# Mixture-of-experts layer: routing weights travel with the gathered rows, and experts add onto token rows by accumulating scatters

## The chip, the core and the metric

The kernel runs on one core of a Trainium2 chip. The metric is the device time of one launch in microseconds (us); the runs of the kernel before are summed up by their median.

## What is computed

Two transformer layers over 2048 tokens of width 512, all in float32 except the second attention's queries and keys. Layer 0 is attention and a mixture of 64 experts, of which each token uses 8; layer 1 is attention and a dense ternary feed-forward. The part that the change touches is the mixture of experts and what stands on both sides of it:

```python
# x: (2048, 512) after attention, residual and layer norm
logits = x @ router_weight.T                      # (2048, 64)
probs = softmax(logits)
topw, topi = top_k(probs, 8)
topw = topw / sum(topw, axis=-1)
# each expert takes at most CAPACITY = 256 tokens, in order; a token beyond is dropped
pos = (cumulative count of the expert so far) - 1
xe = zeros((64, 256, 512)).at[flat_e, pos].set(x_rep, mode='drop')
g, u = split(einsum('ech,ehf->ecf', xe, gate_up_proj))       # 2 x 192 columns
ye = einsum('eci,eih->ech', silu(g) * u, down_proj)
y = sum over k of topw[k] * ye[flat_e[k], pos[k]]  (0 where dropped)
x2 = layernorm(x + y)                              # then Wq, Wk, Wv of layer 1
```

## The kernel before

The program is six stages that run one after the other, with a barrier of all engines between them: `attention0`, `route`, `experts`, `combine`, `attention1`, `finish`. Tiles in the profile are named after the stage: `rt_` is route, `ex_` experts, `cb_` combine. Every engine has its instructions written out in its own order; the waits are semaphores that the code sets by hand. P = 128 is the number of partitions, NT = 16 the number of token tiles of 128 rows, E = 64 experts, CAP = 256 slots an expert.

**route** works in 8 rounds of two token tiles, and each engine has its own loop over rounds `r`. TensorE multiplies the attention output of a tile with Wo (`project`, 8 instructions a tile, tile `ps_o`), transposes the normed tile (`turn`), multiplies it with the router's weights (`logits`), counts the tokens each expert has so far (`count`), and adds up one-hot products that become the table of tokens for each slot (`slots`). VectorE adds the residual and takes the moments (`moments`), finishes the norm's scale (`scales`), takes the top 8 of 64 logits (`choose`), and turns ranks into slots (`places`, of which the tiles `hit`, `valued`, `found`, `at`, `one_hot` are parts). In a round TensorE runs count(r-2), turn of the tiles of round r-1, project of the tiles of round r, logits(r-1), slots(r-3); VectorE runs moments(r), places(r-2), scales(r), choose(r-1). moments(r) waits for project of round r; count(r-2) waits for choose(r-2). The normed rows go to HBM as `x1` (in the profile `mid_x`). The weights and the slot of each of a token's eight choices stay in SBUF as `w_all` and `slot_all`.

**experts** loops over 64 experts through the helper `pipeline(engine, stages, tiles, lag)`: a pair `(k, part)` runs part `e` in step `e + k`. GpSimd gathers an expert's 256 rows from `x1` with two indirect DMAs (tile `xe`), TensorE transposes them (`turn`, step e), multiplies with gate and up weights (`up`, step e + 1, 24 instructions of 256 columns) and with the down weights (`down`, step e + 2); VectorE makes the gated product, ScalarE copies the result from PSUM to the tile `y` (`out`, two instructions), and SP's queue stores `y` to its place in `expert_out`, [64 x 256, 512] in HBM. Weights are loaded by SP's queue one expert ahead. The tiles `xe`, `y`, `ps_g` and the weights have two buffers, `ps_t` and `ps_y` one.

**combine** loops over the 16 token tiles with the same helper. For each tile GpSimd issues eight indirect DMAs, one for each of a token's choices, which gather rows of `expert_out` into `part` (two buffers); VectorE adds them to the row of x1 in eight multiply-adds (L1839), makes the norm and writes `x2`; TensorE transposes it, multiplies with Wv (`values`) and, when four tiles are there, with Wq and Wk (`products`, three items of four tiles each, `ps_ab`); ScalarE adds biases, GpSimd and VectorE rotate (`times_sin`, `rotate`). Ahead of the first tile stand the loads of Wv and of the last layer's weights and the quantising of the latter (`quantise`, L1818 to L1829), in which VectorE and TensorE wait for each other.

## Time and profile before

| what | value |
|---|---|
| median of 3 runs | 2933.77 us (2931.12 to 2937.31) |
| profiled execution | 2928.58 us, of which the span of instructions is 2926.8 us |
| TensorE busy | 85% of the span |
| VectorE busy | 63% |
| GpSimd busy | 54% |
| ScalarE busy | 40% |
| bytes read from / written to HBM | 209.66 / 73.92 MB |

The span runs from the first to the last instruction; the profiled execution's own time lies 1.8 us over it and 5.2 us (0.2%) under the median of the runs. Shares of busy time are averages over six stages of different kinds; what an edit is worth has to be read from its stage. "PEclk" in a row is the granted clock of TensorE as a share of full speed; "DMA share" is the mean busy share of the core's 16 DMA engines.

### The profile page before, as it was taken

To read this page: it belongs to the slowest core of one execution; us is meant where nothing else is said; L and a number is where in the kernel's file an instruction comes from. 1 tells how busy PE (TensorE), PEld (TensorE's weight loads), DVE (VectorE), ACT (ScalarE), POOL (GpSimd) and SP (SyncE) were. 2 spreads that over 40 slices of the span, in tenths; PEclk is the share of its full clock that TensorE was granted. 3 is DMA by queue.
4 is the path that set the end of the run, shared out by engine and by line. 5 is a ranking of instruction groups with operands and counts; after the bars stand their busy time and mean duration, and the time that the engine had idled before them with its cause. 6 is when DMAs were issued, how large, how long until landed. Compare 5 with 4: busy or idle time off the path is not lost. (4 is left out here: it accounts for less than half of the span.)

```text
span 2926.8 us, 42485 instructions
## 1 busy us (share of the span) xinstructions
PE 2479.0 (85%) x16082; PEld 1282.6 (44%) x16082; DVE 1843.3 (63%) x2675; ACT 1175.6 (40%) x1541; POOL 1581.7 (54%) x709
## 2 busy tenths in 40 slices
PE   8899999999999998555799999992455588888888
PEld 3344444444444443234677777771232122222234
DVE  5777776667767671157444444444785878787557
ACT  1105555555555556122233333330111256566633
POOL 1008898898989898310222222215774458537733
PEclk9999999999999999777899999995677789999999
DMA  6513444434335335320588888875763000000022
GB/s 220 188 56 73 91 94 109 108 84 120 87 84 111 85 76 109 117 65 30 180 261 252 259 255 256 259 221 186 236 186 98 24 19 9 20 12 8 9 94 90
DMA packets 165146, 354.21 MB, mean 121 GB/s; under 512 B 18304, under 2 KB 71168, under 8 KB 155520
## 3 DMA queue, kind: packets, MB, share of 16 engines
q1 hardware_dynamic: 133488, 210.49, 22.2%
q0 software_dynamic: 31504, 141.58, 19.9%
q8 instruction: 107, 1.75, 0.3%
q14 instruction: 47, 0.39, 0.0%
HBM read 209.66 MB, written 73.92 MB: 97 GB/s over the span
## 5 line engine op out<-in xcount | busy, mean ns | idle before, releaser
L677 DVE TENSOR_REDUCE at_top<-at_pair 128x2 f32<-128x1024 f32 x512 | 622.4, 1221 | 269.7 <-PE at_pair L511 269.6
L369 POOL TENSOR_TENSOR at_acc<-at_acc,at_prob 128x2048 f32<-128x2048 f32 x155 | 720.5, 4649 | 100.0 <-DMA at_prob<-at_prob 70.1
L615 ACT ACTIVATE at_prob<-at_pair 128x1024 f32<-128x1024 f32 x512 | 522.8, 1025 | 490.6 <-PE at_pair L533 470.3
L533 PE MATMUL at_pair<-at_q,at_k 64*128 64x512 f32 x2048 | 417.1, 487 | 0.0
L1005 DVE TENSOR_REDUCE at_top<-at_pair 128x2 f32<-128x1024 f32 (+3 forms) x320 | 329.9, 1060 | 110.9 <-PE at_pair L895 57.8
L981 ACT ACTIVATE at_prob<-at_pair 128x1024 f32<-128x1024 f32 (+3 forms) x320 | 280.8, 896 | 212.7 <-PE at_pair L882 112.1
L1543 POOL DMA_INDIRECT ex_xe<-mid_x,ex_at x128 | 148.3, 1159 | 391.7 <-DVE ex_at L1644 369.3
L511 PE MATMUL at_pair<-at_k,at_q 64*128 64x512 f32 x2048 | 342.1, 416 | 12.5 <-issue 9.0
L1571 PE MATMUL ex_ps_g<-ex_xeT,ex_gu 128*128 128x256 f32 x1536 | 343.3, 380 | 0.0
L1571 PEld LDWEIGHTS ex_ps_g<-ex_xeT,ex_gu 128*128 128x128 f32 x1536 | 288.5, 191 | 36.1
L547 PE MATMUL at_ps_v<-at_prob,v 128*32 128x512 f32 x2048 | 274.5, 608 | 2.4 <-ACT at_both L621 2.4
L511 PEld LDWEIGHTS at_pair<-at_k,at_q 64*128 64x128 f32 x2048 | 174.9, 185 | 134.6 <-ACT at_prob L615 79.5
L813 POOL TENSOR_TENSOR at_acc<-at_acc,at_prob 128x2048 f32<-128x2048 f32 x48 | 217.6, 4532 | 26.3 <-ACT at_prob L981 21.3
L530 PE MATMUL at_pair<-at_shift,at_ones 64*128 64x512 bf16 x1024 | 200.3, 388 | 18.4 <-DVE at_neg L694 11.6
L533 PEld LDWEIGHTS at_pair<-at_q,at_k 64*128 64x128 f32 x2048 | 201.1, 193 | 12.9
L1783 POOL DMA_INDIRECT cb_part<-mid_expert_out,cb_at x128 | 146.5, 1144 | 75.5 <-issue 47.1
L530 PEld LDWEIGHTS at_pair<-at_shift,at_ones 64*128 64x128 bf16 x1024 | 49.1, 93 | 312.7 <-issue 234.6
L895 PE MATMUL at_pair<-at_k,at_q 64*128 64x512 bf16 (+3 forms) x640 | 118.2, 373 | 61.0 <-DVE at_q L773 21.1
L931 PE MATMUL at_ps_v<-at_prob,v 128*32 128x512 f32 (+3 forms) x1280 | 155.7, 559 | 4.3 <-ACT at_raw L988 4.3
L1631 DVE TENSOR_TENSOR ex_hid<-ex_silu,ex_ps_g 128x256 f32<-128x256 f32 x64 | 27.0, 422 | 204.8 <-ACT ex_silu L1596 204.8
L366 POOL TENSOR_TENSOR at_acc<-at_prob 128x2048 f32<-128x2048 f32 x16 | 73.3, 4582 | 152.1 <-ACT at_prob L615 151.9
L917 PE MATMUL at_pair<-at_q,at_k 64*128 64x512 bf16 (+3 forms) x640 | 116.0, 364 | 30.8 <-DVE at_top L1005 23.1
(239 smaller groups left out, 3329.6 us busy)
## 6 DMA issues: line engine op xcount, KB each, us to landing
at_prob<-at_prob POOLq DMA_DIRECT2D x65, 1024.0 KB, 7.4
ex_gu<-in_gate_up SPq DMA_DIRECT2D x64, 768.0 KB, 5.2
mid_expert_out<-ex_y SPq DMA_DIRECT2D x64, 512.0 KB, 3.4
mid_qk<-at_k SPq DMA_DIRECT2D x64, 256.0 KB
ex_dn<-in_down SPq DMA_DIRECT2D x64, 256.0 KB, 5.5
at_k<-mid_qk SPq DMA_DIRECT2D x8, 1024.0 KB, 8.5
at_q<-mid_qk SPq DMA_DIRECT2D x32, 256.0 KB, 5.9
at_q<-mid_qk SPq DMA_DIRECT2D x128, 64.0 KB, 5.5
```

The source lines that it names most:

```text
L369: pool.tensor_tensor(acc[u % 2][:], acc[u % 2][:], prob[s % NP][:], ALU.add).then_inc(pool_done, 1)
L511: mm = pe.matmul(bank("top", n)[:, r, :], q[u % 3][p][o][at, j * P:(j + 1) * P], k[g % 2][p][at, part * QC:(part + 1) * QC], start=(o == 0 ...
L530: pe.matmul(to[:, r, :], ones2[at, :], shift[u % 2][p][at, :], start=True, stop=False)
L533: mm = pe.matmul(to[:, r, :], k[g % 2][p][at, kt * P:(kt + 1) * P], q[u % 3][p][o][at, :], start=False, stop=(o == 1))
L547: mm = pe.matmul(ps_v[h * D:(h + 1) * D, :], v_sb[:, kt, d:d + D], prob[s % NP][:, h, :], start=(s == first), stop=(s == last), skip_group ...
L615: act.activation(prob[s % NP][:, 2 * p:2 * p + 2, :], bank("score", 2 * s + p)[:], ACT.Exp, scale=D ** -0.5).then_inc(exp_done, 1)
L677: dve.reduce_max(top[u % 2][:, 2 * p:2 * p + 2, j, part], bank("top", n)[:], AX).then_inc(top_done, 1)
L813: pool.tensor_tensor(acc[u % 2][:], acc[u % 2][:], prob[s % NP][:], ALU.add).then_inc(pool_done, 1)
L931: mm = pe.matmul(ps_v[h * D:(h + 1) * D, lo:], v_sb[:, kt, g * D:(g + 1) * D], prob[s % NP][:, h, lo:], start=(s == first), stop=(s == las ...
L981: act.activation(prob[s % NP][:, 2 * p:2 * p + 2, lo:], bank("score", 2 * s + p)[:, :, lo:], ACT.Exp).then_inc(exp_done, 1)
L1005: dve.reduce_max(top[u % 2][:, 2 * p:2 * p + 2, j, part], bank("top", n)[:, :, 0:plan.keys(n)], AX).then_inc(top_done, 1)
L1571: mm = pe.matmul(ps_g[b][:, n, :], gu[b][:, k, lo:hi], xeT[b][:, k, :], start=(k == 0), stop=(k == HC - 1))
```

## The change

- **route**: beside `x1` each tile is stored a second time, as the first value of `x2sum` [2048 + 256, 512], the residual onto which the experts will add. `x1` gets 64 more columns: a token's weight for every expert, zero where it isn't chosen (new helper `weights`, new ScalarE instructions on all 64 logits, `store_weights`). What made `slot_all` and `w_all` is gone. Two loops are written in another order: TensorE's round begins with `project` in place of ending with it, and VectorE's has `scales` and `choose` ahead of `places`. The table of tokens is float32 and names a spare row (2048 and up) for a slot without a token.
- **experts**: gathered rows are 576 columns wide (2304 bytes, before 2048). VectorE copies the expert's weight for each slot out of them (`shares`) and ScalarE scales by it while it evacuates PSUM (`out`). The store on SP's queue is gone; GpSimd issues two indirect DMAs an expert that add the 256 rows of `y` onto the rows of `x2sum` in HBM (`scatter`). As two experts can hit the same row, `scatter(e)` first waits until both DMAs of `scatter(e-1)` have landed. A buffer of `y`, and of the indices `to`, is free when POOL has seen the landing of the scatter that used it (`landed`).
- **combine**: the eight gathers and the eight multiply-adds of a tile are gone; SP's queue loads one row a token from `x2sum` into `z` (four buffers), and VectorE norms it (`normed`). The loads of Wv and of the last layer's weights come after the first loads of `z`, and `quantise` is spread over steps 5 to 7.

The core of the diff:

```diff
-                    sp.dma_start(t["x1"][n * P:(n + 1) * P, :], x1[n % 4][:]).then_inc(x1_out[n % 4], 16)
+                    sp.dma_start(t["x1"][n * P:(n + 1) * P, 0:H], x1[n % 4][:]).then_inc(x1_out[n % 4], 16)
+                    sp.dma_start(t["x2sum"][n * P:(n + 1) * P, :], x1[n % 4][:]).then_inc(x1_out[n % 4], 16)
+
+                def store_weights(r):
+                    sp.wait_ge(weight_ready, PAIR * (r + 1))
+                    sp.dma_start(t["x1"][PAIR * r * P:PAIR * (r + 1) * P, H:H + E].rearrange("(i p) e -> p i e", p=P),
+                                 weight[r % 2][:]).then_inc(weight_out[r % 2], 16)
...
                 for r in range(1, NR + 3):
+                    if r < NR:
+                        project(2 * r)
+                        project(2 * r + 1)
                     if 0 <= r - 2 < NR:
                         count(r - 2)
                     if r - 1 < NR:
                         turn(2 * r - 2)
                         turn(2 * r - 1)
-                    if r < NR:
-                        project(2 * r)
-                        project(2 * r + 1)
-                    if r - 1 < NR:
                         logits(r - 1)
...
+                        act.activation(dense[:, i, :], logit[r % 2][:, i, :], ACT.Exp, bias=nbest[r % 2][:, i:i + 1]).then_inc(dense_ready, 1)
...
-                    dve.wait_ge(expo_ready, 2 * r + 2)
-                    v = c.mark(dve.reciprocal(rtotal[:], total[b][:]))
-                    w = c.mark(dve.scalar_tensor_tensor(slot[:], by_k, float(CAP), at[:], ALU.mult, ALU.add))
-                    dve.wait_ge(step, v)
-                    v = c.mark(dve.tensor_tensor(weight[:], expo[b][:], rtotal[:].unsqueeze(2).to_broadcast([P, PAIR, TOPK]), ALU.mult))
-                    dve.wait_ge(step, w)
-                    c.mark(dve.tensor_scalar(slot_all[:, 2 * r:2 * r + 2, :].rearrange("p i k -> p (i k)"), slot[:], SLOTS - 1.0, None, ALU.min))
-                    dve.wait_ge(step, v)
-                    done(dve.scalar_tensor_tensor(w_all[:, 2 * r:2 * r + 2, :].rearrange("p i k -> p (i k)"), at[:], float(CAP),
-                                                  weight[:].rearrange("p i k -> p (i k)"), ALU.is_lt, ALU.mult))
+
+                def weights(r):
+                    b = r % 2
+                    dve.wait_ge(expo_ready, PAIR * (r + 1))
+                    done(dve.reciprocal(rtotal[:], total[b][:]))
+                    dve.wait_ge(dense_ready, PAIR * (r + 1))
+                    if r >= 2:
+                        dve.wait_ge(weight_out[b], 16 * (r // 2))
+                    for i in range(PAIR):
+                        dve.scalar_tensor_tensor(weight[b][:, i, :], dense[:, i, :], rtotal[:, i:i + 1], chosen[:, 2 * r + i, :],
+                                                 ALU.mult, ALU.mult).then_inc(weight_ready, 1)
 
                 dve.wait_ge(const, NCONST)
                 for r in range(NR + 2):
                     if r < NR:
                         moments(r)
-                    if r >= 2:
-                        places(r - 2)
-                    if r < NR:
                         scales(r)
                     if 1 <= r <= NR:
                         choose(r - 1)
+                    if r >= 2:
+                        weights(r - 2)
+                        places(r - 2)
...
+                    done(dve.scalar_tensor_tensor(token_of[:, :, h], unused[:], spare[:, h:h + 1], rows_of[:, h, :], ALU.mult, ALU.add))
...
-                def store(e, b):
-                    sp.wait_ge(y_ready, e * CT + CT + 2)
-                    sp.dma_start(t["expert_out"].rearrange("(e c p) h -> e p c h", p=P, c=CT)[ds(e, 1), :, :, :].rearrange("e p c h -> (e p) c h"),
-                                 y[b][:]).then_inc(y_out[b], 16)
-
-                for b in range(2):
-                    sp.sem_inc(y_out[b], 16)
-                pipeline(sp, [(0, load_gu), (1, load_dn), (2, store)], E, 2)
-                for b in range(2):
-                    sp.wait_ge(y_out[b], 16 * (E // 2 + 1))
+                pipeline(sp, [(0, load_gu), (1, load_dn)], E, 2)
 
             @block.gpsimd
             def _(pool):
                 make_identity(pool, ident, const)
+                pool.sem_inc(landed, 2)
+                pool.sem_inc(share_ready, 2)
 
                 def gather(e, b):
 
                     pool.wait_ge(at_ready, e + 1)
+                    pool.wait_ge(share_ready, e + 1)
                     pool.sem_inc(at_seen, 1)
                     for c in range(CT):
                         pool.indirect_dma_start(xe[b][:, c, :], None, t["x1"], bass.IndirectOffsetOnAxis(ap=at[b][:, c:c + 1], axis=0),
                                                 bounds_check=S - 1, oob_is_err=False).then_inc(xe_in[b], 16)
 
-                pipeline(pool, [(0, gather)], E, 2)
+                def scatter(e, b):
+
+
+                    if not isinstance(e, int) or e >= 1:
+                        pool.wait_ge(y_out[1 - b], visits(e, b) * (16 * CT) + 16 * CT * b)
+                        pool.sem_inc(landed, 1)
+                    pool.wait_ge(to_ready, e + 1)
+                    pool.wait_ge(y_ready, e * CT + CT + 2)
+                    pool.sem_inc(to_seen, 1)
+                    for c in range(CT):
+                        pool.indirect_dma_start(t["x2sum"], bass.IndirectOffsetOnAxis(ap=to[b][:, c:c + 1], axis=0), y[b][:, c, :], None,
+                                                compute_op=ALU.add).then_inc(y_out[b], 16)
+
+                pipeline(pool, [(0, gather), (4, scatter)], E, 6)
+                for b in range(2):
+                    pool.wait_ge(y_out[b], 16 * CT * (E // 2))
...
-                    act.wait_ge(y_out[b], visits(e, b) * 16 + 16)
+                    act.wait_ge(landed, e + 1)
+                    act.wait_ge(share_ready, e + 3)
+                    act.sem_inc(share_seen, 1)
                     for c in range(CT):
-                        act.activation(y[b][:, c, :], ps_y[:, c, :], ACT.Copy).then_inc(y_ready, 1)
+                        act.activation(y[b][:, c, :], ps_y[:, c, :], ACT.Identity, scale=share[:, ds(e * CT + c, 1)]).then_inc(y_ready, 1)
...
+                def targets(e, b):
+
+                    dve.wait_ge(landed, e + 1)
+                    dve.tensor_copy(to[b][:], tokens[:, ds(e * CT, CT)]).then_inc(to_ready, 1)
...
+                def shares(e, b):
+
+                    dve.wait_ge(t_full, e + 3)
+                    dve.tensor_copy(share[:, ds(e * CT, CT)].unsqueeze(2), xe[b][:, :, ds(H + e, 1)]).then_inc(share_ready, 1)
+
+                pipeline(dve, [(0, turn), (0, shares), (0, next_indices), (2, split_weights), (1, product), (2, targets)], E, 2)
...
                 def load(n, b):
-                    b %= 2
-                    sp.wait_ge(part_used, n + 1)
-                    sp.dma_start(x1[b][:], token_tile(t["x1"], n)).then_inc(x1_in[b], 16)
+                    sp.wait_ge(z_used, n + 1)
+                    sp.dma_start(z[b][:], token_tile(t["x2sum"], n)).then_inc(z_in[b], 16)
+                    if isinstance(n, int) and n == 2:
+                        sp.dma_start(wv[:], t["wv1"].rearrange("(c p) o -> p c o", p=P)).then_inc(w_in, 16)
+                        sp.dma_start(bv[:], t["bv1"].partition_broadcast(P)).then_inc(w_in, 16)
...
+                    if isinstance(n, int) and n == 4:
+                        sp.dma_start(wf[:].rearrange("p (c o) -> p c o", c=HC), t["wffn"].rearrange("(c p) o -> p c o", p=P)).then_inc(wf_in, 16)
...
-                pipeline(sp, [(3, store), (1, load), (8, store_item)], NT, LAG, 4)
+                pipeline(sp, [(0, load), (3, store), (8, store_item)], NT, LAG, 4)
...
-                def gather(n, b):
-                    b %= 2
-                    pool.wait_ge(part_used, n + 1)
-                    pool.wait_ge(at_ready, n + 1)
-                    pool.sem_inc(at_seen, 1)
-                    for k in range(TOPK):
-                        pool.indirect_dma_start(part[b][:, k, :], None, t["expert_out"], bass.IndirectOffsetOnAxis(ap=at[b][:, k:k + 1], axis=0),
-                                                bounds_check=SLOTS - 1, oob_is_err=False).then_inc(part_in[b], 16)
...
-                    for k in range(TOPK):
-                        last = x1[b][:] if k == 0 else z[:]
-                        dve.wait_ge(sum_step, c.mark(dve.scalar_tensor_tensor(z[:], part[b][:, k, :], wt[b][:, k:k + 1], last, ALU.mult, ALU.add)))
-                    dve.sem_inc(part_used, 1)
...
+                def normed(n, b):
+                    dve.wait_ge(z_in[b], (n // 4 if isinstance(n, int) else (n - b) // 4) * 16 + 16)
+                    dve.wait_ge(x2_out[b % 2], visits(n, b % 2) * 16 + 16)
+                    norm.on_vector(dve, z[b][:], n)
+                    dve.tensor_scalar(x2[b % 2][:], z[b][:], norm.mv[:, 0:1], norm.rstd[:], ALU.subtract, ALU.mult).then_inc(x2_ready, 1)
                     dve.wait_ge(x2_ready, n + 1)
+                    dve.sem_inc(z_used, 1)
...
-                pipeline(dve, [(4, values), (8, rotate), (2, sums), (0, indices)], NT, LAG, 4)
+                pipeline(dve, [(2, normed), (4, values), (8, rotate), (0, quantise)], NT, LAG, 4)
...
-                pipeline(pe, [(3, turn), (3, values), (6, products)], NT, LAG, 4)
+                pipeline(pe, [(0, quantise), (3, turn), (3, values), (6, products)], NT, LAG, 4)
...
-    "x1": ([S, H], F32),
-    "expert_out": ([SLOTS, H], F32),
+    "x1": ([S, H + E], F32),
+    "x2sum": ([S + CAP, H], F32),
```

Where instructions come to stand:

VectorE in `route`, one round of the steady state (from `moments` on; `rt_hit` to `rt_one_hot` are `places`, `rt_guess` to `rt_offset` are `scales`, `rt_logit` to `rt_indexf` are `choose`):

```order
-L1396 TENSOR_SCALAR rt_var<-rt_mv 128x2
-L1428 TENSOR_TENSOR rt_hit<-rt_expert,rt_indexf 128x1024
...
-L1442 TENSOR_SCALAR rt_one_hot<-rt_place,rt_at 128x256 x16
...
-L1400 RECIPROCAL rt_guess<-rt_root 128x2
...
-L1421 TENSOR_TENSOR rt_chosen<-rt_rest,rt_logit 128x128
...
+L1420 TENSOR_SCALAR rt_var<-rt_mv 128x2
+L1424 RECIPROCAL rt_guess<-rt_root 128x2
...
+L1445 TENSOR_TENSOR rt_chosen<-rt_rest,rt_logit 128x128
...
+L1452 TENSOR_TENSOR rt_hit<-rt_expert,rt_indexf 128x1024
...
+L1466 TENSOR_SCALAR rt_one_hot<-rt_place,rt_at 128x256 x16
```

`places` has moved behind `scales` and `choose`, so that what TensorE's `turn` and `count` wait for comes first.

GpSimd's loop in `experts` (its body is two experts; `ex_y` is the scaled result, `ex_to` the rows it goes to):

```order
-L1543 DMA ex_xe<-mid_x,ex_at 128x512 x2
-L1540 REGISTER_ALU
-L1543 DMA ex_xe<-mid_x,ex_at 128x512 x2
+L1566 DMA ex_xe<-mid_x,ex_at 128x576 x2
...
+L1579 DMA mid_x2sum<-ex_y,ex_to 2304x512 x2
+L1562 REGISTER_ALU
+L1566 DMA ex_xe<-mid_x,ex_at 128x576 x2
...
+L1579 DMA mid_x2sum<-ex_y,ex_to 2304x512 x2
```

Between the gathers of two experts there now stand the two scatters of an expert four steps earlier, with their wait for the landing of the pair before.

VectorE in `combine`, the first tile (the rows of the norm between the two pieces are the same in both):

```order
-L1809 COPY cb_wt<-w_all 128x8
-L1810 COPY cb_at<-slot_all 128x8
-L1818 TENSOR_REDUCE cb_mass<-cb_xT_all 128x1
...
-L1839 SCALAR_TENSOR_TENSOR cb_z<-cb_part,cb_wt,cb_x 128x512
-L1839 SCALAR_TENSOR_TENSOR cb_z<-cb_part,cb_wt,cb_z 128x512 x7
...
+L1869 TENSOR_SCALAR cb_x<-cb_z,cb_norm_mv,cb_norm_rstd 128x512
```

The quantising and the eight multiply-adds no longer stand ahead of the first norm.

## Rows read from the trace of the kernel before

**Rows 1.** Busy time by stretch: route, experts, combine (engines, granted clock, DMA share, GB/s).

```profile
1196.40:1402.30 205.90, 120.05 (x712) 80.31 (x712) 111.00 (x428) 46.47 (x86) 21.75 (x25) 0.76 0.21 69
1402.30:1984.30 582.00, 562.34 (x2560) 445.31 (x2560) 272.69 (x514) 192.82 (x385) 148.79 (x130) 0.98 0.79 245
1984.30:2273.70 289.40, 131.97 (x362) 72.87 (x362) 192.09 (x352) 38.37 (x73) 178.53 (x143) 0.68 0.56 177
```

**Rows 2.** Timeline of route, VectorE: start us, duration, line (idle before).

```profile
1292.48 0.69 DVE L1387 TENSOR_TENSOR rt_z<-rt_ps_o,rt_xb 128x512 f32<-128x512 f32 x1 [2.69 <-PE rt_ps_o L1277]
...
1294.76 1.22 DVE L1428 TENSOR_TENSOR rt_hit<-rt_expert,rt_indexf 128x1024 bf16<-128x1024 f32 x1
...
1303.07 0.17 DVE L1400 RECIPROCAL rt_guess<-rt_root 128x2 f32<-128x2 f32 x1
...
1305.82 0.17 DVE L1423 CAST rt_indexf<-rt_index 128x16 f32<-128x16 uint32 x1
...
1316.62 0.69 DVE L1387 TENSOR_TENSOR rt_z<-rt_ps_o,rt_xb 128x512 f32<-128x512 f32 x1 [2.69 <-PE rt_ps_o L1277]
```

**Rows 3.** The same round on TensorE.

```profile
1306.75 1.95 PE L1285 MATMUL rt_ps_t<-rt_ident,rt_x 128*128 128x128 f32 x8
1308.49 8.09 PE L1277 MATMUL rt_ps_o<-rt_wo,rt_ct 128*128 128x512 f32 x16
...
1318.15 1.95 PE L1313 MATMUL rt_ps_s<-rt_valued,rt_one_hot 128*128 128x128 bf16 x32
```

**Rows 4.** Timeline of experts: an index copy on VectorE, gathers on GpSimd.

```profile
1704.45 0.17 DVE L1644 COPY ex_at<-token_of 128x2 uint32 x1
...
1705.49 1.31 POOL L1543 DMA_INDIRECT ex_xe<-mid_x,ex_at  x1 [6.00 <-DVE ex_at L1644]
...
1707.11 1.01 POOL L1543 DMA_INDIRECT ex_xe<-mid_x,ex_at  x1 [0.30 <-issue]
...
1714.18 1.38 POOL L1543 DMA_INDIRECT ex_xe<-mid_x,ex_at  x1 [6.07 <-DVE ex_at L1644]
```

**Rows 5.** The same experts: evacuation on ScalarE, store on SP's queue.

```profile
1711.01 1.08 ACT L1608 ACTIVATE ex_y<-ex_ps_y 128x512 f32<-128x512 f32 x2 [1.85 <-PE ex_ps_y L1584]
...
1712.26 0.41 SPq L1525 DMA_DIRECT2D mid_expert_out<-ex_y  x1
```

**Rows 6.** DMA of 1450 to 1950 us, in experts: queue, packets, MB, share of 16 engines.

```profile
q1 hardware_dynamic: 58705, 97.76, 61.5%
q0 software_dynamic: 9193, 30.10, 20.7%
```

**Rows 7.** DMA of 300 to 1000 us, in attention0, where q0 holds accumulating DMAs alone.

```profile
q0 software_dynamic: 6480, 47.19, 33.8%
...
at_prob<-at_prob POOLq DMA_DIRECT2D x45, 1024.0 KB, 7.5
```

**Rows 8.** Tile ex_xe in experts: gathers from issue to landing.

```profile
DMA to landing us min/median/max: 3.8/5.9/7.2
```

**Rows 9.** Tile cb_part: combine's gathers from issue to landing.

```profile
DMA to landing us min/median/max: 3.4/4.1/10.3
```

**Rows 10.** Timeline of combine, VectorE: the norm of one late tile.

```profile
2219.92 0.69 DVE L1089 BATCH_NORM_STATS2 cb_norm_stats<-cb_z 128x6 f32<-128x512 f32 x1 [0.15 <-DVE cb_z L1839]
...
2222.15 0.57 DVE L1843 TENSOR_SCALAR cb_x<-cb_z,cb_norm_mv,cb_norm_rstd 128x512 f32<-128x512 f32 x1
```

**Rows 11.** Groups of combine: busy us, mean ns, idle before.

```profile
L1783 POOL DMA_INDIRECT cb_part<-mid_expert_out,cb_at x128 | 146.5, 1144 | 75.5 <-issue 47.1 <-DVE cb_at L1810 27.1 <-DVEq L1840 0.9
L1839 DVE SCALAR_TENSOR_TENSOR cb_z<-cb_part,cb_wt,cb_z 128x512 f32<-128x512 f32 x112 | 84.2, 752 | 4.0
```

**Rows 12.** Timeline of combine, TensorE: the last tile's values and the last three items.

```profile
2241.66 2.07 PE L1897 MATMUL cb_ps_v<-cb_wv,cb_x2T 128*128 128x128 f32 x8 [1.17 <-ACT cb_xT_all L1925]
2243.53 15.07 PE L1910 MATMUL cb_ps_ab<-cb_xT_all,cb_wq 128*128 128x512 f32 x32
2258.43 3.60 PE L1910 MATMUL cb_ps_ab<-cb_xT_all,cb_wk 128*128 128x512 f32 x8
```

More of the change, by code:

```diff
@@ L1146, in make_identity, with route @@
                        pattern=[[-1, P]], channel_multiplier=1).then_inc(sem, 1)
-def route(nc, t, w_all, slot_all, token_of):
+def route(nc, t, token_of):
     NR = NT // 2
@@ L1488, in experts @@
         at = [ph.sb(f"at{b}", [P, CT], U32) for b in range(2)]
-        xe = [ph.sb(f"xe{b}", [P, CT, H]) for b in range(2)]
+        to = [ph.sb(f"to{b}", [P, CT], U32) for b in range(2)]
+        xe = [ph.sb(f"xe{b}", [P, CT, H + E]) for b in range(2)]
+        share = ph.sb("share", [P, E * CT])
         xeT = [ph.sb(f"xeT{b}", [P, HC, CAP]) for b in range(2)]
@@ L1831, in sums @@
[L1831 to L1843 removed]
+                quanted = Count(quant)
@@ L1877, in _, with quantise @@
                 pe.wait_ge(const, 3)
[L1878 to L1884 removed]
+                def quantise(n, b):
+                    if not isinstance(n, int):
+                        return
+                    if n == 6:
+                        pe.wait_ge(quant, 1)
+                        pe.matmul(ps_w[:], ones[:], mass[:], start=True, stop=True).then_inc(quant_mm, 1)
+                    if n == 7:
+                        pe.wait_ge(quant, QUANT_OPS)
+                        for c in range(HC):
+                            mm = pe.matmul(ps_r[:], beta_row[:, c, :], f32(last["wt"][:, c, :]), start=(c == 0), stop=(c == HC - 1))
+                        mm.then_inc(quant_mm, 1)
                 def turn(n, b):
@@ L1893, in values @@
                 def values(n, b):
+                    if isinstance(n, int) and n == 0:
+                        pe.wait_ge(w_in, 32)
                     pe.wait_ge(t_read, 2 * n + 4)
@@ L2188, in build @@
                 (("wo", [P, HC, H], F32), ("wt", [P, HC, H], F32R), ("bo", [P, H], F32), ("gamma", [P, H], F32), ("row", [P, H], F32))}
-        route(nc, t, w_all, slot_all, token_of)
+        route(nc, t, token_of)
         recycle(nc)
         experts(nc, t, token_of)
-        combine(nc, t, w_all, slot_all, v1, last)
+        combine(nc, t, v1, last)
         attention1(nc, t, v1)
```

149 lines of the change are left out of this document (69 added, 80 removed).

## The prediction

> **What bounds the kernel now.** I read first the busy time by stretch, because six stages follow each other behind barriers and a mean over them says nothing [rows 1]. The reader is to see three different stages. In experts TensorE is busy 562 of 582 us at a granted clock of 0.98: that stage is paced by TensorE. In route no engine is full (TensorE 120 and VectorE 111 of 206 us, clock 0.76): a chain of waits sets it. In combine VectorE (192) and GpSimd (179 of 289 us) carry the load and TensorE waits at clock 0.68. Then the timelines. In route the second `z` of a round starts at 1292.48 and the next round's at 1316.62, so a round takes 24.14 us; inside it VectorE does places from 1294.8 to 1303.1, then scales and choose to 1306.0 [rows 2], and only then TensorE can count and turn, and after that it projects for 8.1 us [rows 3], for which VectorE's next round waits. So 14.2 us of VectorE and about 10 us of TensorE stand one behind the other. In experts two gathers start 8.69 us apart (1705.49 and 1714.18) [rows 4]: the period of one expert.
>
> **Route: a shorter chain.** With project first on TensorE and places last on VectorE the two run side by side. VectorE's work in a round: moments 3.0 (0.6 for the first `z`, 2.4 for the rest), places 8.3, scales and choose 2.9 [rows 2]. Four small operations of 0.15 us or so leave, two of 64 columns come, and the square root of ScalarE, hidden behind places before, is now waited for (0.4, an estimate): about 15. TensorE's: turn 1.95, project 8.09, logits 1.9, slots 1.95, count 0.8 (1305.99 to 1306.75) [rows 2, 3], sum 14.7. I take 15.3 a round, and 17 for the first full one, in which logits come late. Five steps from round 2 to round 7: before 5 x 24.14 = 121, now 17 + 4 x 15.3 = 78, that is -43; ahead of round 2 one project no longer stands in the chain, -8. **-51**, taken as -50. Bounds: 17 a round gives -44, 14.2 gives -58. Covered are: the second store of each tile and the weights' store (SP's queue; DMA share 0.21 [rows 1]), four more short ScalarE instructions a round (ScalarE is busy 46 of 206 us), the memset of 1024 columns on GpSimd, which lies beside the first loads. The last table costs four more operations on the path, about 1 us.
>
> **Experts: what the scatter costs.** On TensorE nothing changes; the scale in ScalarE's evacuation takes the place of a copy in an instruction of the same size (0.54 us) [rows 5] and ScalarE has two thirds of its time free [rows 1]. Two copies of 2 columns on VectorE (0.17 each) are covered too. The question is the scatter's own loop: scatter(e) waits until both DMAs of scatter(e-1) have landed. Its links: GpSimd's start after the wait, 0.9 (from the end of VectorE's index copy, 1704.62, to the gather at 1705.49 [rows 4]); from the start of the first indirect DMA to the start of the second 1.6 (1705.49 to 1707.11) [rows 4]; from issue to landing of the second. For the last, gathers of the same bytes take 5.9 in the busy experts stage [rows 8] and 4.1 in combine [rows 9]. An accumulate reads its target too. From attention0: 47.19 MB in 33.8% of 700 us, 45 DMAs, is 5.26 us of all 16 engines for 1 MB [rows 7], 200 GB/s. Gathers in experts move 30.10 MB in 20.7% of 500 us, 291 GB/s, and SP's queue 97.76 MB in 61.5%, 318 GB/s [rows 6]. So 512 KB of stores, 1.65 us of the engines, becomes 2.63 us of accumulation, and each half lands about 0.5 later: 5.9 + 0.5 = 6.4. Loop: 0.9 + 1.6 + 6.4 = **8.9 us against 8.69**. With the calmer landing of 4.1 (+ 0.5) it is 7.1, and nothing is felt; with 7.2, the longest gather [rows 8], and 2 us for read and write one behind the other in HBM, 11.7 (0.9 + 1.6 + 7.2 + 2).
>
> The DMA engines themselves: now 82.2% of 8.69 us are 7.14 us an expert [rows 6]; less 1.65, plus 2.63, plus an eighth more on 1.8 us of gathers (0.22) gives 8.34, 96% of the period. That leaves no slack, so landings will lie above the middle. A rule speaks against the change here. The Trainium skill, "Collectives: The Full Stack", section on the bandwidth ceiling, says that a reduce reads two sources on one ring and runs at about half the rate of a copy. By it the scatter would need 3.3 us, the engines 9.0 us an expert, and the stage would be bound by them at +0.3 x 64 = 20 us, a case that lies within what I take below. The row of attention0 shows a factor of 1.6 rather than 2 against SP's queue, with pieces of 8 KB in place of 2.
>
> I take a period of 9.2: 64 x 0.5 = **+33**. GpSimd has room: two gathers 2.6, two scatters 2.6 to 3, two starts of 0.9, sum 7.4 of 8.69. The gathers are issued later by about one scatter pair, at 1715.8 in the frame of [rows 5] (`y` is ready at 1712.1, scatter issued to 1715.8), and are needed a period and more after that; landed by 1724, needed at 1728. At the end of the stage the last `y` waits for the scatter before it, then start and issue (2.5 to the second's start) and a landing of 4.6, 7 us, in place of one store that needs 1.7 of data and lands within 3 (an estimate): **+5**. Should the loop decide, the waits climb from `landed` to ScalarE's `out`, from there through `ps_y` to TensorE's `down`.
>
> **Combine: a new bound.** Away go 128 multiply-adds of 0.75 us (96 us of VectorE), 128 indirect DMAs of 1.14 plus 0.3 us between them (185 us of GpSimd) [rows 11]. What is left on VectorE for a tile: norm 2.8 (2219.92 to 2222.72) [rows 10], values and, in three steps of four, the rotation (3.1 together, an estimate from their sizes); under 6. TensorE is longer: an item of Wq is 16 instructions, 7.5 us (15.07 for two), Wk 3.6, values 2.07 [rows 12], transposes 1. Between an item's end and the next values ScalarE adds the bias and copies the transposes twice; 1.17 of that is seen as TensorE's wait without a bias [rows 12], with it I estimate 2.6, and with values at the full clock (1.6) 4.2 us. A group of four tiles: 2 x (7.5 + 4.2) + (3.6 + 4.2) + 4.2 = 35 us. Ahead of the first item: load of `z` 5, four norms with the table load of ScalarE 14, turn and values 3: 22 to 25. In the first group the quantising's 8 instructions on TensorE (7) and a wait for its weights (5) come in. Then two groups of 35 and the last of 30 to the end of the rotations, as the last three items now (2243.5 to 2273.7 [rows 12, 1]). Sum: 24 + 35 + 12 + 70 + 30 = 171, and 5 for TensorE's low clock at the start: **176 against 289, -113**. Bounds: 155 (items overlap the copies) and 205 (all items of the first two groups at the low clock, 6.8 us more each for four and half for two).
>
> attention1 and finish are untouched. Sum: -50 + 33 + 5 - 113 = -125, made against the span of 2926.8: 2802. The profiled execution lies 1.8 over its span and 5 under the median, so for the median 2934 - 125 = **2809**.
>
> **The rivals.**
> 1. *The scatter is hidden.* With landings of 4.6 us (combine's 4.1 [rows 9] and 0.5) the loop is 7.1 and experts keep 8.69. For it: the accumulating 1 MB of attention0 lands in 7.5 with 5.3 of data [rows 7], so its fixed part is near 2. Against: DMA share at 96%. Time 2809 - 33 = 2776. The Trainium skill, "DMA: Bandwidth & Descriptors", section on the anatomy of a DMA, gives about 2.0 us plus bytes at 436 GB/s: 2.6 us for a half, a loop of 5.1, and so this case; the trace's 5.9 for gathers says that this holds for a quiet chip at most.
> 2. *The loop is long.* Read-modify-write in HBM and contention bring it to 10.5: 64 x 1.8 = +116, time 2892.
> 3. *Accumulating rows of 2 KB cost far more than their bytes* (the other side). The price known is for packets of 8 KB (6480 packets for 45 DMAs [rows 7], 144 each, of which I take 128 for data), 0.66 us each (5.26 x 16 / 128). If a packet cost that whatever its size, 256 rows would take 10.5 us of the engines and an expert 16.2: 64 x 7.5 = +480, 3250. It decides from a period of 8.69 + 158/64 = 11.2 on, where the gains (163 less the tail's 5) are eaten: that is 5.5 us of engines for one expert's scatter, or a landing of 8.6. Against: nothing says that packets don't follow each other closely.
> 4. *Combine stays slow.* TensorE gets the low clock (0.68 now [rows 1]) through most of it, an item 13.7 in place of 7: +60, 2870. Against: it would be busy four fifths of the time, and in experts, where it is, the clock is 0.98.
>
> That the change does nothing is no case: 281 us of work leave two engines that carry combine.
>
> **How the numbers follow.** Forecast 0.45, rival 1 0.22, rival 2 0.13, rival 3 and all else over the break-even 0.11, rival 4 0.09. Range 2740 to 2900: rival 1 with route and combine at their better bounds (-8, -21) is 2747, rival 2 is 2892; what is left out is rival 3 and the outer edges, near 0.2. A difference of 0.2%, 6 us, is what this kernel's measurement can tell: faster 0.88, same 0.01, slower 0.11.
>
> **What would show it.** Right: a round of route (one `z` pair to the next) near 15 us, the stage near 155; two first gathers of experts 9.0 to 9.5 apart, GpSimd waiting before its scatter for a landing of the one before, TensorE below full in the stage; combine near 176 with TensorE's items one behind the other and VectorE waiting for them. Wrong: a period of 8.69, or over 10; DMA share near 1.0 with landings of 10 us; combine over 205.

## The result, and the profile after

The changed kernel takes 2847.38 us (median of 4 runs, 2838.34 to 2852.91), the kernel before 2932.44 beside it: the ratio is 0.971, with a 95% interval of 0.9675 to 0.9746. The forecast was 2809 (2740 to 2900). The spans of the two profiled executions are 2926.8 and 2836.5 us: 90 us less, where 125 had been forecast (85 less by the medians). The profiled execution of the changed kernel is the fastest of its four runs, 9 us under their median, so that differences of stages made against it come out some 9 us smaller than those of the medians.

The same three stages after, by stretch (span, busy us of TensorE, its weight loads, VectorE, ScalarE and GpSimd, granted clock, DMA share, GB/s), against [rows 1]:

```profile
1195.00:1343.20 148.20, 108.81 (x712) 71.71 (x712) 114.94 (x416) 49.77 (x102) 23.12 (x27) 0.87 0.41 131
1343.20:1969.90 626.70, 571.32 (x2560) 443.01 (x2560) 288.09 (x642) 203.90 (x385) 354.77 (x258) 0.97 0.91 234
1969.90:2179.20 209.30, 128.04 (x362) 73.62 (x362) 78.93 (x192) 37.65 (x74) 32.71 (x16) 0.76 0.25 85
```

| | before | after | difference | forecast |
|---|---|---|---|---|
| route | 205.9 | 148.2 | -57.7 | -50 |
| experts | 582.0 | 626.7 | +44.7 | +38 |
| combine | 289.4 | 209.3 | -80.1 | -113 |
| attention0, and attention1 with finish | 1196.4 + 653.1 | 1195.0 + 657.3 | +2.8 | 0 |

Route and experts came near the terms; combine is 33 us over its own and outside the bound of 205 that I had given it, which was one of the signs named for a wrong forecast.

**Route.** VectorE's `z` and TensorE's `project` of two rounds, against [rows 2, 3]:

```profile
1258.03 1.28 DVE L1411 TENSOR_TENSOR rt_z<-rt_ps_o,rt_xb 128x512 f32<-128x512 f32 x2
...
1269.38 3.23 DVE L1466 TENSOR_SCALAR rt_one_hot<-rt_place,rt_at 128x256 bf16<-128x256 bf16 x16
1272.52 1.28 DVE L1411 TENSOR_TENSOR rt_z<-rt_ps_o,rt_xb 128x512 f32<-128x512 f32 x2
```

```profile
1259.97 7.09 PE L1299 MATMUL rt_ps_o<-rt_wo,rt_ct 128*128 128x512 f32 x16
1268.23 0.34 PE L1327 MATMUL rt_ps_c<-rt_chosen,rt_onesb 128*128 128x64 bf16 x6 [1.17 <-DVE rt_found L1461]
...
1268.67 1.07 PE L1307 MATMUL rt_ps_t<-rt_ident,rt_x 128*128 128x128 f32 x8
...
1274.45 7.08 PE L1299 MATMUL rt_ps_o<-rt_wo,rt_ct 128*128 128x512 f32 x16
```

A round is 14.5 us (1258.03 to 1272.52), both `z` come in one piece because project is done when VectorE gets there, and between `z` and the next `z` VectorE is idle for less than half a microsecond at a time: it is the bound. TensorE's clock rose as well (0.76 to 0.87), so that project takes 7.1 instead of 8.09 and turn 1.07 instead of 1.95.

**Experts.** GpSimd's queue of one expert, and below it TensorE at the same time:

```profile
1608.94 1.62 POOL L1579 DMA_INDIRECT mid_x2sum<-ex_y,ex_to  x1 [2.46 <-issue]
1610.87 1.57 POOL L1579 DMA_INDIRECT mid_x2sum<-ex_y,ex_to  x1 [0.31 <-issue]
1612.74 1.27 POOL L1566 DMA_INDIRECT ex_xe<-mid_x,ex_at  x1 [0.30 <-issue]
1614.32 1.05 POOL L1566 DMA_INDIRECT ex_xe<-mid_x,ex_at  x1 [0.31 <-issue]
1617.91 1.62 POOL L1579 DMA_INDIRECT mid_x2sum<-ex_y,ex_to  x1 [2.54 <-issue]
```

```profile
1609.89 1.09 PE L1600 MATMUL ex_ps_t<-ex_ident,ex_xe 128*128 128x128 f32 x8 [0.39 <-DMA ex_xe<-mid_x,ex_at]
```

The scatters of 1450 to 1850 us (tile x2sum): who waited for them, how often, and their landing; then all that TensorE waited for, and the DMA queues of that stretch, against [rows 6, 8]:

```profile
  POOL mid_x2sum L1579: 106.1, 39
...
DMA to landing us min/median/max: 4.9/6.3/8.0
```

```profile
PE ex_ps_t L1600 <- DMA ex_xe<-mid_x,ex_at: 19.6, 23, 2.7
```

```profile
q0 software_dynamic: 19182, 47.63, 54.6%
q1 hardware_dynamic: 32336, 50.73, 40.6%
```

The loop can be read off, as means over the 42 periods of that stretch, with the landings that the trace holds: from the start of an expert's first scatter DMA to that of its second 1.97 us, from there to the second's landing 6.23 (its median is 5.98; the 6.3 above is of both together), from that landing to the next scatter's start 1.12, together 9.32. 43 experts in 400 us are 9.30 us each. GpSimd's wait shows as "issue" in the timeline; the view of the tile puts 106.1 us of it down to the scatter before. TensorE's waits stand ahead of `turn`: the gather that it needs was issued behind the scatter pair.

**Combine.** One step between two items, in order of time, on TensorE, ScalarE and VectorE:

```profile
2052.30 9.05 PE L1944 MATMUL cb_ps_ab<-cb_xT_all,cb_wq 128*128 x16
2061.20 0.60 PE L1922 MATMUL cb_ps_t<-cb_ident,cb_x 128*128 128x128 f32 x4
2067.07 2.04 PE L1931 MATMUL cb_ps_v<-cb_wv,cb_x2T 128*128 128x128 f32 x8 [5.27 <-DVE v L1877]
2068.90 7.59 PE L1944 MATMUL cb_ps_ab<-cb_xT_all,cb_wq 128*128 x16
```

```profile
2061.47 1.27 ACT L1973 ACTIVATE cb_ab<-cb_ps_ab,cb_bq 128x512 f32<-128x512 f32 x2 [13.44 <-PE cb_ps_ab L1944]
2062.91 0.60 ACT L1958 ACTIVATE cb_x2T<-cb_ps_t 128x512 f32<-128x512 f32 x1 [0.17 <-ACT cb_ab L1973]
2063.41 0.59 ACT L1959 ACTIVATE cb_xT_all<-cb_ps_t 128x512 f32 x1
2063.88 0.30 ACT L1125 ACTIVATE cb_norm_root<-cb_norm_mv,cb_norm_eps 128x1 f32<-128x1 f32 x1
```

```profile
2064.21 0.16 DVE L1102 RECIPROCAL cb_norm_guess<-cb_norm_root 128x1 f32<-128x1 f32 x1 [10.18 <-ACT cb_norm_root L1125]
2064.41 0.99 DVE L1106 SCALAR_TENSOR_TENSOR cb_norm_fix<-cb_norm_guess,cb_norm_var 128x1 f32<-128x1 f32 x1
...
2065.82 0.55 DVE L1869 TENSOR_SCALAR cb_x<-cb_z,cb_norm_mv,cb_norm_rstd 128x512 f32<-128x512 f32 x1
2066.63 0.29 DVE L1877 TENSOR_TENSOR v<-cb_ps_v,cb_bv 128x128 f32 x1 [0.27 <-DVE cb_x L1869]
```

The reader is to see a relay over three engines: bias, two copies and root on ScalarE; the rest of the norm on VectorE; then the copy of the *last* tile's values out of `ps_v`; only then TensorE's next values. TensorE had finished those last values as its item began (2050.47 to 2052.51), but the copy is queued behind the norm. From the start of `turn` behind the one item to the start of the next lie 7.7 us (2061.20 to 2068.90); gaps below are counted in the same way.

### The profile page after: what moved, and what is told of

Same layout as the page of the kernel before. It is cut to its first block and busy times, and to the rows that moved or that the text cites. A ratio compares the mean times of both kernels' runs of the same rounds, so it can differ in the third digit from the quotient of the medians.

```text
span 2836.5 us, 42643 instructions
## 1 busy us (share of the span) xinstructions
PE 2476.9 (87%) x16082; PEld 1272.7 (45%) x16082; DVE 1749.0 (62%) x2631; ACT 1189.7 (42%) x1557; POOL 1643.3 (58%) x711
## 5 line engine op out<-in xcount | busy, mean ns | idle before, releaser
L1579 POOL DMA_INDIRECT mid_x2sum<-ex_y,ex_to x128 | 206.5, 1613 | 210.5 <-issue 167.1
```

The lines of the kernel that those rows point to most:

```text
L1579: pool.indirect_dma_start(t["x2sum"], bass.IndirectOffsetOnAxis(ap=to[b][:, c:c + 1], axis=0), y[b][:, c, :], None, compute_op=ALU.add).th ...
```

## The experiments

Stages of experiments are read as above; each is compared with the kernel before on the same chip (2934 to 2935 us).

**1. Combine, VectorE's `values` ahead of the norm.**

```diff
-                pipeline(dve, [(2, normed), (4, values), (8, rotate), (0, quantise)], NT, LAG, 4)
+                pipeline(dve, [(4, values), (2, normed), (8, rotate), (0, quantise)], NT, LAG, 4)
```

> Combine alone is changed: VectorE's values (the copy of TensorE's value product out of its buffer) stands ahead of the norm of the tile two further on. Theory A: combine is slower than forecast because of a ring: TensorE's item ends, ScalarE adds the bias (1.3 us), copies the transposes (1.1), takes the root (0.3), VectorE finishes the norm (2.2) and only then copies the values out (0.3), for which TensorE's next values wait; 7.6 us lie between two items where I forecast 4.2. With the copy first, norm and copy leave the ring: about 4.9 us between items, some 2.7 us less for each of about 12 tiles: combine about 209 - 32 = 177 us, time about 2816. Theory B: combine is slow because TensorE's granted clock is 0.75 there and the items themselves last long (8.5 us in place of 7.5); then the order on VectorE gives at most 5 us, 2842 or more.

Measured: 2802.12 us, ratio 0.9555 (0.9532 to 0.9579), 45 us under the changed kernel by the medians and 34 by the spans of the profiled executions (2802.7 and 2836.5); combine 173.4. Its stage, and TensorE in the same place:

```profile
1971.96:2145.40 173.44, 115.43 (x362) 63.27 (x362) 79.50 (x192) 38.02 (x73) 32.72 (x15) 0.81 0.31 102
...
2051.59 1.16 PE L1931 MATMUL cb_ps_v<-cb_wv,cb_x2T 128*128 128x128 f32 x8 [2.25 <-ACT cb_xT_all L1959]
2052.58 7.03 PE L1944 MATMUL cb_ps_ab<-cb_xT_all,cb_wq 128*128 x16
2059.45 0.60 PE L1922 MATMUL cb_ps_t<-cb_ident,cb_x 128*128 128x128 f32 x4
2062.29 1.16 PE L1931 MATMUL cb_ps_v<-cb_wv,cb_x2T 128*128 128x128 f32 x8 [2.24 <-ACT cb_xT_all L1959]
2063.29 5.29 PE L1944 MATMUL cb_ps_ab<-cb_xT_all,cb_wk 128*128 x8
```

3.8 us between items in place of 7.7, the wait is for ScalarE's copy. The items became shorter too: the nine items of the first three groups (two of Wq and one of Wk each) took 65.3 us together, and now 60.1, and the granted clock of the stage is 0.81 in place of 0.76. Which item is short differs between executions: the second Wq item of a group takes 7.03 us three times here, and 7.03, 8.73 and 8.73 in the second trace of this kernel (experiment 2), whose nine take 60.7. Theory A holds, though it forecast only 31 us for the whole, and what B took for the cause is in part a consequence.

**2. ScalarE's copies and root ahead of the bias as well.**

```diff
-                pipeline(act, [(7, add_bias), (3, turn), (2, lambda n, b: norm.on_scalar(act, n))], NT, LAG, 4)
+                pipeline(act, [(3, turn), (2, lambda n, b: norm.on_scalar(act, n)), (7, add_bias)], NT, LAG, 4)
```

> As the one before, and on ScalarE the copies of the transposes and the root stand ahead of the bias of the last item. Theory A: the bias (1.3 us and its 0.2 us of start) leaves the ring too: about 4 us between items, combine about 168 us, time about 2806, 8 to 16 us under the one before. Theory B: no more than 5 us under the changed kernel.

Combine took 161.9 us, with 2.8 us between items, but the kernel 2804.42, no less than the first. Both were run again, in five rounds:

> The kernel with VectorE's values first in combine once more, in five rounds beside the next one, because the stage got 11.5 us shorter by the second move (173.4 to 161.9) and the whole time did not. Theory S (the stages without a change drift between executions: attention0 and the last two stages were 5 us longer each in the profiled one): 2802 again.

> With ScalarE's copies ahead of the bias as well. Theory S: over five rounds some 8 to 12 us under the run beside it, 2790 to 2796. Theory G (what combine saves is given back later, by attention1 at a lower clock): within 3 us of the run beside it, and attention1 and finish again at 662 us against 657.

Measured: 2802.49 (2798.79 to 2805.41) and 2800.69 (2795.36 to 2803.56); ratios 0.9555 (0.9542 to 0.9568) and 0.9546 (0.9531 to 0.9561). Combine 173.6 and 156.7, its granted clock 0.80 and 0.87; attention1 with finish 653.6 and 662.8. The intervals overlap: the second move shortens its stage by 12 to 17 us, and no gain of the whole can be told. Theory S missed its number. G's numbers came (1.8 us, 662.8), but its cause is not shown: the last two stages took about 653, 657 or 663 us in all traces here with the same instructions, and 663 came in these two traces with this move and in those of experiments 4 and 7 too, which leave combine alone, while experiment 8, which has the move, shows 658. The granted clock of the first 50 us of attention1 is 0.63 in the two of 653 and 0.56 to 0.59 in the others. What chooses among them stays open.

**3. Experts, two scatter targets.** (Not in the lines below: the second tensor, and the stores of zeros into it in route.)

```diff
-                    if not isinstance(e, int) or e >= 1:
-                        pool.wait_ge(y_out[1 - b], visits(e, b) * (16 * CT) + 16 * CT * b)
-                        pool.sem_inc(landed, 1)
+                    if not isinstance(e, int) or e >= 2:
+                        pool.wait_ge(y_out[b], visits(e, b) * (16 * CT))
+                    pool.sem_inc(landed, 1)
...
-                        pool.indirect_dma_start(t["x2sum"], bass.IndirectOffsetOnAxis(ap=to[b][:, c:c + 1], axis=0), y[b][:, c, :], None,
+                        pool.indirect_dma_start(t["x2odd" if b else "x2sum"], bass.IndirectOffsetOnAxis(ap=to[b][:, c:c + 1], axis=0), y[b][:, c, :], None,
```

> Even experts add onto the token rows, odd ones onto a second tensor of zeros (nine stores of 512 KB more in route), so a scatter needs no longer wait for the landing of the one just before, only for the last but one. Combine reads the first tensor alone: the odd experts' share is left out. The same DMAs run in experts, byte for byte. Theory L, the landing loop sets the period (start 0.9, 1.94 between the two issue starts, landing 6.3, sum 9.1): without it TensorE paces again at 8.7 to 8.8 us, experts 590 to 597 in place of 627, time about 2815. Theory D, the 16 DMA engines set it (share 0.96 of 9.3 us are 8.9 us an expert): the period stays at 9.0 to 9.3, experts 610 or more, time 2832 or more, the DMA share 0.97 or over, landings longer than 6.3.

Measured: 2806.96 us, ratio 0.9577 (0.9554 to 0.96). Its experts stage, then all engines and the two queues from 1450 to 1850 us:

```profile
1347.80:1937.40 589.60, 561.43 (x2560) 444.40 (x2560) 285.96 (x642) 203.66 (x385) 341.14 (x259) 0.97 0.97 249
```

```profile
1450.00:1850.00 400.00, 400.00 (x1842) 317.40 (x1841) 205.32 (x461) 145.37 (x276) 245.29 (x185) 1.00 1.02 264
...
q0 software_dynamic: 20607, 51.26, 62.9%
q1 hardware_dynamic: 34593, 54.27, 39.1%
```

46 experts in 400 us are 8.70 each: TensorE's pace. Theory L holds. The two shares add up to 102%, gathers land in 6.6 in place of 4.9, and no TensorE wait is shown: the share is not what limited the stage. The scatters land in 5.9 (median), though more bytes move (264 GB/s in place of 246).

**4. Experts, a pause in the loop.**

```diff
                         pool.sem_inc(landed, 1)
+                    pool.memset(idle[:], 0.0).then_inc(idled, 1)
+                    pool.wait_ge(idled, e + 1)
```

> GpSimd fills a spare tile of 1024 columns (0.95 us, 1.05 with its wait) between the landing of the last scatter and the next one. The DMAs are untouched. Theory L: each period grows by what is put into the loop, 9.3 to about 10.3, less what shorter landings in calmer traffic give back (0.2 to 0.4): +40 to +60, time 2887 to 2907. Theory D: GpSimd has slack, the period grows by 0.3 at most: under +20, time under 2867.

Measured: 2878.04 us, ratio 0.9811 (0.9794 to 0.9827), +31; experts 662.2 us (+35.5), 41 experts in 400 us, 9.76 each. GpSimd's queue:

```profile
1613.62 0.95 POOL L1577 MEMSET ex_idle<- 128x1024 f32 x1 [1.05 <-DMA mid_x2sum<-ex_y,ex_to]
1615.50 1.64 POOL L1583 DMA_INDIRECT mid_x2sum<-ex_y,ex_to  x1 [0.93 <-DVE ex_to L1665]
```

Its scatters' landing, 1450 to 1850 us:

```profile
DMA to landing us min/median/max: 4.9/5.8/7.2
```

Below the range of L, above that of D: a delay in the loop reaches the end, but only half of it. From the landing of a scatter to the start of the next it is 2.02 us in the mean, where it was 1.12, so the pause put in 0.90; the second scatter's landing fell from 6.23 to 5.73 in the mean, more than the 0.2 to 0.4 that I had allowed. Together that is 0.40, and the period grew by 0.46. The loop decides. Why the landing got shorter is not shown: the stretch moves 235 GB/s in place of 246, but in experiment 3 it moved 264 and the scatters landed in 5.9 as well.

**5. Experts, plain scatters.**

```diff
-                        pool.indirect_dma_start(..., y[b][:, c, :], None, compute_op=ALU.add).then_inc(y_out[b], 16)
+                        pool.indirect_dma_start(..., y[b][:, c, :], None).then_inc(y_out[b], 16)
```

> The changed kernel with scatters that write their rows in place of adding to them: same DMAs, rows, bytes, order and waits. The sum over experts is left out: a token row keeps what was written last. Theory A, the addition is what costs (about 3.1 us of the 16 engines for one expert's 512 KB, landing 6.3): a plain scatter should cost near the store's 1.65, land in about 5, the landing loop 0.9 + 1.94 + 4.9 = 7.7 stays under TensorE's 8.69: experts about 590, time about 2812. Rival B, the indirect form with rows of 2 KB costs and the addition little: landing 5.8 or more, period 9.1 or more, time 2835 or more.

Measured: 2798.57 us, ratio 0.9539 (0.9523 to 0.9554); experts 586.9. Queue q0 and the scatter of 1450 to 1850 us:

```profile
q0 software_dynamic: 14721, 51.27, 38.9%
...
mid_x2sum<-ex_y,ex_to POOLq DMA_INDIRECT x92, 3.0
```

The trace has the size and the time of every packet, and in q0 of that stretch gathers and scatters differ in size. The 5889 packets of the plain scatters (4096 bytes) took 944 us, that is 944 / 16 / 46 = 1.28 us of the 16 engines for an expert. The changed kernel's 11006 (2048 bytes) took 2241 us, 2241 / 16 / 43 = 3.26. The same adding scatters took 3.84 in experiment 3 and 3.63 in experiment 4, so this is no fixed price: a packet's time includes what it waits. The addition costs 2.5 times the plain write or more, lands in 6.3 against 3.0, and the issue on GpSimd takes 1.62 against 1.16 us. Theory A holds, and was too careful (landing about 5, time 2812); B is out.

**6. Route, TensorE in its old order; 7. VectorE in its old order.**

```diff
                 for r in range(1, NR + 3):
-                    if r < NR:
-                        project(2 * r)
-                        project(2 * r + 1)
                     if 0 <= r - 2 < NR:
                         count(r - 2)
                     if r - 1 < NR:
                         turn(2 * r - 2)
                         turn(2 * r - 1)
+                    if r < NR:
+                        project(2 * r)
+                        project(2 * r + 1)
```

> Route alone: TensorE in the order of before (count and turn ahead of project), VectorE in the new one. By the chains read from the trace: project's end, moments 2.4, scales and choose 2.9, the start of TensorE 0.3, count and turn 1.6 to 2.8, project 7.1 to 8.1: 15 to 16.7 a round against 14.5, so +3 to +13 over six rounds, time 2850 to 2860. If, as my prediction put it, the gain needs both moves, the round goes back towards 20 to 24 and the time to 2880 or more.

```diff
                         moments(r)
-                        scales(r)
-                    if 1 <= r <= NR:
-                        choose(r - 1)
                     if r >= 2:
                         weights(r - 2)
                         places(r - 2)
+                    if r < NR:
+                        scales(r)
+                    if 1 <= r <= NR:
+                        choose(r - 1)
```

> Route alone: VectorE in the order of before (weights and places ahead of scales and choose), TensorE in the new one. TensorE's project then waits for nothing of this round of VectorE, and places waits for a count that stands right behind project: VectorE is full, the round stays at 14.5 to 15, time within 5 us of 2847. If the gain needs both moves, the round is 17 or more and the time 2862 or more.

Measured: 2886.43 us, ratio 0.9841 (0.9824 to 0.9857), route 192.7; and 2843.98 us, ratio 0.9693 (0.9677 to 0.9709), route 151.1. TensorE of the first of the two:

```profile
1271.73 0.37 PE L1327 MATMUL rt_ps_c<-rt_chosen,rt_onesb 128*128 128x64 bf16 x4 [6.13 <-DVE rt_found L1462]
...
1272.29 1.95 PE L1307 MATMUL rt_ps_t<-rt_ident,rt_x 128*128 128x128 f32 x8
1274.03 8.70 PE L1299 MATMUL rt_ps_o<-rt_wo,rt_ct 128*128 128x512 f32 x16
...
1292.38 0.48 PE L1327 MATMUL rt_ps_c<-rt_chosen,rt_onesb 128*128 128x64 bf16 x6 [6.14 <-DVE rt_found L1462]
```

20.7 us a round. Here I expected 15 to 16.7 and missed a link: `count` waits until `places` has read the one buffer `ps_c` (`rt_found`), and in the old order `turn` and `project` are queued behind that wait. TensorE's order alone gives 55 of the 58 us, nearly the whole gain; VectorE's alone some 13.

**8. All that helped, with the whole computation.** Two targets, both loaded and added in combine, and both moves there:

```diff
                     sp.dma_start(z[b][:], token_tile(t["x2sum"], n)).then_inc(z_in[b], 16)
+                    sp.dma_start(zo[b][:], token_tile(t["x2odd"], n)).then_inc(z_in[b], 16)
...
+                    dve.tensor_tensor(z[b][:], z[b][:], zo[b][:], ALU.add).then_inc(added, 1)
```

> Whole computation, three things together on top of the changed kernel: two scatter targets (even and odd experts), whose sum VectorE forms in combine (one more load and one addition of 0.7 us a tile); in combine VectorE's values ahead of the norm, and ScalarE's copies ahead of the bias. From the runs of the parts: experts 590 in place of 627 (-37), combine 162 in place of 209 (-47), the stores of zeros in route +4, the second load and the addition +3 to +10 in combine: 2847 - 70 to 77 = 2770 to 2777. If the parts stand in each other's way (the two loads a tile late, TensorE's clock lower), 2790 or more.

Measured: 2766.19 us (2764.19 to 2767.88), ratio 0.9426 (0.941 to 0.9441), 81 us under the changed kernel:

```profile
1197.90:1350.80 152.90, 110.28 (x712) 73.09 (x712) 119.11 (x416) 49.77 (x102) 23.01 (x27) 0.86 0.48 158
1350.80:1940.80 590.00, 561.31 (x2560) 444.29 (x2560) 285.85 (x642) 203.62 (x385) 341.19 (x259) 0.97 0.98 249
1940.80:2107.95 167.15, 114.81 (x362) 63.74 (x362) 93.36 (x208) 37.15 (x74) 35.18 (x16) 0.82 0.38 131
```

The parts add up: +4.7 in route, -36.7 in experts, -42.2 in combine, +3.9 in the stages that nothing changed; that is the 70 us between the spans (2836.5 and 2766.2). The median lies 4 us under the forecast range.

## Why the prediction was right, and where not

**Route, -50, measured -57.7.** The step held, and was 0.8 us a round too long: I let TensorE and VectorE alternate as the bound at 15.3, measured were VectorE's 14.5. I had kept TensorE's parts at their old durations, and the clock rose once the chain was gone. That it takes both moves is refuted by experiment 7: project ahead of count nearly does it alone, because count's wait for VectorE then no longer stands in front of project.

**Experts, +33 and +5, measured +39 and +6** (first to last gather 536.3 and 575.2 us; from there to the stage's end 44.1 and 50.0). The loop was the right mechanism: forecast 0.9 + 1.6 + 6.4 = 8.9, read 1.12 + 1.97 + 6.23 = 9.32. The period was forecast 9.2 and is 9.30, but the 0.3 from 8.9 to 9.2 had been added for engines without slack, while what was missing lay in the start and in the second issue: that the two numbers meet so closely is luck. Two steps beside the loop were not right. The wait does not climb from `landed` to ScalarE and `ps_y`; it reaches TensorE through the gathers, which stand behind the scatters on GpSimd: 23 waits of 19.6 us in all for `ex_xe` between 1450 and 1850, where 43 x 0.61 = 26 us were lost; the rest is TensorE's own work, busy 8.84 us an expert (380.32 / 43) in place of 8.70 in experiment 3.

And "96% of the period. That leaves no slack" took the DMA share for a limit: in experiment 3 it is 1.02 and TensorE paces. The scatter's own engine time, forecast 2.63, is 3.26 to 3.84 by the packets. The rule of half the rate ("Collectives: The Full Stack" in the Trainium skill, section on the bandwidth ceiling), by which I had worked out 3.3, was nearer than my reading of attention0's 8 KB pieces; the measured factor to a plain scatter is 2.5. The engines never became the bound (experiment 3), so the +20 by that rule has no place; the addition costs through its landing.

**Rival 1** (hidden) was written with a landing of 4.6, but any of the second scatter under 8.69 - 1.12 - 1.97 = 5.6 would have hidden the loop; it is 6.23 in the mean, and 5.03 at the least. The forecast won over it by 0.6 us of landing. The 2.6 us of "DMA: Bandwidth & Descriptors" (the Trainium skill, section on the anatomy of a DMA) comes near the 3.0 of a plain scatter in experiment 5, not an adding one. **Rival 2** had the size wrong (10.5). **Rival 3**: an expert's scatter is 256 packets of 2 KB (11006 for 43 experts), at 2241 / 11006 = 0.20 us each, under a third of 0.66: a packet of 2 KB costs far less than one of 8 KB. **Rival 4** named the clock rightly (0.76) and not its price: a Wq item takes 8.46 us in the mean (below) and not 13.7.

**Combine, -113, measured -80.1: the step that failed.** By parts: to the first item 32.2 (forecast 24), the first group 50.2 (47 and the 5 for the clock), the next two 49.9 and 46.2 (35 each), the end 30.8 (30): 8 - 2 + 26 + 1 = 33 us. In the next two groups some 19 us of the excess lie in the gaps and 6 in the items. Mis-sized is "Between an item's end and the next values ScalarE adds the bias and copies the transposes twice ... and with values at the full clock (1.6) 4.2 us": it is 7.7. I followed the data (`ps_t` to `x2T` to values) and left out the buffer: `ps_v` must be free, its copy on VectorE stands behind the norm of a later tile, and that norm waits for a root which ScalarE takes after bias and copies. Experiment 1 moves that copy alone, and combine is 173.4 us, where I had forecast 176. That the sum then nearly meets is in part luck: its first group takes 38.5 us, not 52, because the quantising costs the 3.6 us of its matmuls and not the 12 that I had put down, and the way to the first item takes 30.4, not 24, of which 3.0 are a wait for the quantising's reduction. For the same reason the 50.2 of the changed kernel met its 52 by luck.

The other share of the miss is the clock: the six Wq items before the last pair take 7.59 to 9.05 us, 8.46 in the mean, in place of 7.5. With the gaps closed in experiment 1 the same six take 7.03 to 8.55, 7.65 in the mean, and 8.20 in the second trace of that kernel. I had the low clock as a rival and as 5 us at the start, not as something that the gaps bring about.

The misses of route (8 us better than forecast) and of experts (7 worse) cancel; combine's 33 and 3 in the unchanged stages are what the span lies over the forecast 2802. The range, which reached 91 us over the forecast, held all of it.

The rest, attention1 with finish +4.2 and attention0 -1.4, has no changed instruction; their sum, 2.8, is a tenth of a per cent of the time.

## What to carry to other kernels

For the gap between two pieces of work on an engine, write down every semaphore that the next piece waits for, the free buffer as well as the data, and for each the whole queue ahead of the instruction that signals it; the longest of these is the gap. A wait for the DMA that has just been issued makes a loop of issue, landing and start; a second target breaks it, and no saving of bytes was needed here. A high DMA share does not say that work waits for the DMA engines (1.02 in experiment 3, with TensorE never waiting): look for the engine that waits for a landing.

## What the runs showed of the hardware

- An indirect DMA of 128 rows of 2 KB that adds in memory: issue on GpSimd 1.62 us, landing 6.3 (median; 5.8 and 5.9 in experiments 4 and 3, at 235 and 264 GB/s), packet time of 3.26 to 3.84 us of 16 engines for two. The same without addition: 1.16, 3.0, 1.28.
- A DMA share of 1.02 over 400 us went together with a TensorE busy in 400.00 of them.
- Shorter gaps paid twice in combine: the same nine items of TensorE took 65.3 us where the gap between two Wq items was 7.7 us (granted clock of the stage 0.76), 60.1 and 60.7 where it was 3.8 (0.81 and 0.80), 58.6 and 55.9 where it was 2.8 (0.83 and 0.87).
- A VectorE instruction on one column took 0.99 us (at 2064.41 above), and 0.22 at another tile (2079.53); during the first GpSimd worked on 1024 columns (2063.04 to 2065.38). Both ended together, and so they did at two more places where this instruction was long: 0.54 us, ending at 2048.80 with GpSimd at 2048.78, and in experiment 1 0.99 us, ending at 2052.94 with GpSimd at 2052.92. Other VectorE instructions in the same stretches kept their times (the reciprocal 0.16). Not tested further.
